# Cross-attention and a ternary feed-forward on one core: attention pairs without loops, weight sums totalled on TensorE, rounding split over two engines

**Trace summary.** The page is one execution under the profiler, slowest core; times in us unless marked ns, Lnnn a source line. Parts: engine busy times, 40 slices in busy tenths (PEclk is TensorE's granted clock), DMA queues, the critical chain, the costliest instruction groups (busy, mean ns, idle before and its releaser), DMA issues. The chain is left out here.

```text
span 2460.4 us, 52723 instructions
## 1 busy us (share of the span) xinstructions
PE 2247.8 (91%) x16336; PEld 1575.7 (64%) x16336; DVE 1851.5 (75%) x4149; ACT 1598.7 (65%) x3326; POOL 1303.7 (53%) x1679
## 2 busy tenths in 40 slices
PE   3599999999899989998999989998999999859999
PEld 1377776767676757775676667676677777634444
DVE  4577777787678767876777768776777777759997
ACT  3567667777577757775666656675666667636666
POOL 4365656565555545555767666765677655300000
PEclk8799999999999999998999989999999999979999
DMA  6455566777677677766676757776776756555555
GB/s 199 106 109 116 117 116 131 133 137 130 115 130 139 128 124 125 141 124 115 123 147 124 136 119 133 145 130 135 122 144 123 139 109 115 111 152 132 139 139 126
DMA packets 920385, 318.47 MB, mean 129 GB/s; under 512 B 865024, under 2 KB 883232, under 8 KB 919840
## 3 DMA queue, kind: packets, MB, share of 16 engines
q1 hardware_dynamic: 920096, 315.00, 65.3%
HBM read 82.48 MB, written 19.40 MB: 41 GB/s over the span
## 5 line engine op out<-in xcount | busy, mean ns | idle before, releaser
L858 DVE TENSOR_TENSOR khat<-keys_ps,krs 128x512 f32<-128x512 f32 (+1 forms) x384 | 263.7, 687 | 330.9 <-POOL krs L1128 330.9
L1134 POOL TENSOR_TENSOR ksplit<-khat,ksplit 128x512 bf16<-128x512 f32 (+1 forms) x384 | 443.9, 1158 | 60.2 <-ACT ksplit L643 58.7
L1125 POOL TENSOR_SCALAR kvar<-kss 128x4 f32<-128x4 f32 (+1 forms) x384 | 80.2, 209 | 616.7 <-DVE kss L848 614.7
L1128 POOL TENSOR_TENSOR krs<-kvar,minus_half 128x4 f32<-128x4 f32 (+1 forms) x384 | 387.3, 1009 | 32.0
L663 ACT ACTIVATE early<-score_ps,nbias,qrs 100x361 f32<-100x361 f32 x512 | 331.0, 652 | 89.2 <-DVE nbias L876 87.3
L672 ACT ACTIVATE psplit<-early,rden 100x361 bf16<-100x361 f32 x512 | 305.7, 597 | 100.7 <-DVE rden L882 99.3
L23 PE MATMUL keys_ps<-wk_split,ctxT 128*128 128x512 bf16 (+1 forms) x768 | 301.1, 392 | 68.6 <-DVE khat L858 51.4
L648 ACT ACTIVATE ksq<-keys_ps 128x512 f32<-128x512 f32 (+1 forms) x384 | 229.0, 597 | 194.8 <-PE keys_ps L25 194.2
L888 DVE SCALAR_TENSOR_TENSOR psplit<-early,rden,psplit 100x361 bf16<-100x361 f32 x512 | 337.2, 668 | 8.8 <-ACT psplit L672 3.7
L643 ACT ACTIVATE ksplit<-khat 128x512 bf16<-128x512 f32 (+1 forms) x384 | 241.1, 628 | 145.4 <-DVE khat L858 123.8
L866 DVE TENSOR_REDUCE nmax<-score_ps 100x1 f32<-100x361 f32 x512 | 269.3, 526 | 44.3 <-PE score_ps L25 44.1
(11 more groups left out here) (136 smaller groups left out, 5334.5 us busy)
## 6 DMA issues: line engine op xcount, KB each, us to landing
w_raw<-in_ffn SPq DMA_DIRECT2D x96, 256.0 KB, 3.0
ctx_raw<-in_ctx SPq DMA_DIRECT2D x31, 256.0 KB, 3.1
xin<-in_x SPq DMA_DIRECT2D x32, 200.0 KB
xres<-in_x SPq DMA_DIRECT2D x32, 200.0 KB
x_rows<-xres SPq DMA_DIRECT2D x32, 200.0 KB
xin<-x_rows SPq DMA_DIRECT2D x25, 256.0 KB, 2.7
xres<-x_rows SPq DMA_DIRECT2D x25, 256.0 KB, 2.8
out<-xres SPq DMA_DIRECT2D x25, 256.0 KB, 2.0
```

Source lines behind the costliest of these rows:

```text
L858: dve.tensor_tensor(khat[0:KV[t], k, :].rearrange("p (h d) -> p h d", h=G), keys_ps[k][0:KV[t], :].rearrange("p (h d) -> p h d", h=G), rs, ...
L1128: pool.tensor_tensor(krs[0:KV[t], k, :], kvar[0:KV[t], k, :], minus_half[0:KV[t], 0:G], ALU.pow).then_inc(krs_done, 1)
L1134: pool.tensor_tensor(ksplit[0:KV[t], t, 1, :], khat[0:KV[t], (u + t) % 2, :], ksplit[0:KV[t], t, 0, :], ALU.subtract).then_inc(k_lo_done, 1)
```

**Timings so far.**

| what | before |
|---|---|
| time, median of 3 runs | 2459.53 us (2455.47 to 2466.48) |
| the profiled execution: time, span | 2462.24 us, 2460.4 us |
| busy: PE, PEld | 2247.8 us (91%), 1575.7 us (64%) |
| busy: DVE, ACT, POOL | 1851.5 (75%), 1598.7 (65%), 1303.7 us (53%) |
| mean granted TensorE clock | 0.962 |
| share of the chain of waits that ended last | PE 10%, the rest under 1%: it covers the second block alone |
| TensorE idle in 627.1 to 755.8 us, longest wait | 7.5 us for DVE's `qvar` |
| TensorE idle in 1141.9 to 1270.6 us, longest wait | 9.6 us for DVE's `khat` |

**Computes.**

```python
# x: (32, 100, 512), ctx: (32, 361, 256); 16 heads of 128
x = x + tanh(g_xattn[0]) * xattn(layernorm(x), ctx, Wq, Wk, Wv, Wo, gq, gk)
x = x + tanh(g_ffn[0]) * ffn(layernorm(x), w_gate, w_up, w_down)

def xattn(h, c, ...):
    q, k, v = heads(h @ Wq), heads(c @ Wk), heads(c @ Wv)
    q, k = rmsnorm(q, gq), rmsnorm(k, gk)
    return merge(softmax(q @ k.T / sqrt(128)) @ v) @ Wo

def weight_quant(w):                      # for each of the three matrices
    scale = clip(mean(abs(w)), 1e-5)
    return clip(round(w / scale), -1, 1) * scale

def ffn(h, w_gate, w_up, w_down):         # bitlinear rounds its input to 8 bits per row
    return bitlinear(silu(bitlinear(h, w_gate)) * bitlinear(h, w_up), w_down)
```

**Change tried.** All 16 pairs are written out, with the pair's number a constant, and the two loops, the semaphore increments that followed waits on a register, and the increments that made those counts positive are gone. The sums are taken in pairs 1 to 6 into one tile of 128x3x16. At the start of pair 7 DVE reduces that to 128x3, TensorE multiplies it with a 128x128 matrix of ones into a bank of `y_ps`, and DVE makes the three scales and their inverses; `w_scale` stays in SBUF for the second block, which before read partial sums back from `w_sums` in DRAM. In pairs 8 to 13 ACT does the first of the three steps of rounding, POOL the other two; POOL's place for the first of a turn's two chunks comes later in its order. Number and size of the chunks stay as they were.

```diff
-    BODY = 2
-    CHUNKS = BODY * UNITS
+    CHUNKS = 16
-    SUM_LOOPS = (1, 1 + MATRICES)
-    TERN_LOOPS = (1 + MATRICES, 1 + 2 * MATRICES)
+    SUM_PAIR, TERN_PAIR = 1, 8
...
# every engine
-            for i in range(SUM_LOOPS[0] * BODY):
-                for u in range(1, UNITS, 2):
-                    two_turns(i, u, False, i % BODY)
-            for loops, job in ((SUM_LOOPS, "sum"), (TERN_LOOPS, "tern")):
-                with eng.Fori(*loops) as j:
-                    for r in range(BODY):
-                        for u in range(1, UNITS, 2):
-                            two_turns(j * BODY + r, u, False, r, j, job)
-            for i in range(TERN_LOOPS[1] * BODY, PAIRS):
-                for u in range(1, UNITS, 2):
-                    two_turns(i, u, i == PAIRS - 1, i % BODY)
+            for i in range(PAIRS):
+                for u in range(1, UNITS, 2):
+                    two_turns(i, u)
...
# SP
+            def load_chunk(i, u):
+                n, m = sum_chunk_of(i, u), tern_chunk_of(i, u)
+                if n is not None and n > 0:
+                    sp.wait_ge(w_summed, n)
+                if m is not None:
+                    sp.wait_ge(w_summed, MATRICES * CHUNKS)
+                    if m > 0:
+                        sp.wait_ge(w_rounded, m)
+                if n is not None or m is not None:
+                    rows, cols = chunk_at(n if m is None else m)
+                    sp.dma_start(w_raw[:, :], w_ffn[rows, cols]).then_inc(w_raw_in, 16)
...
# TensorE, in pair 7, u == 1, ahead of heads_out
+            def weight_totals(i):
+                eng.wait_ge(w_part_done, 1)
+                eng.wait_ge(y_added, i * 2 + 1)
+                pe.matmul(y_ps[0][:, 0:MATRICES], w_ones[:, :], w_part[:, :], start=True,
+                          stop=True).then_inc(w_total_done, 1)
...
# ACT
+            def weight_chunk(i, u):
+                n, m = sum_chunk_of(i, u), tern_chunk_of(i, u)
+                if n is not None:
+                    eng.wait_ge(w_raw_in, (n + 1) * 16)
+                    act.activation(w_raw[:, :], w_raw[:, :], ACT.Abs,
+                                   accum_out=w_abs[:, n // CHUNKS, n % CHUNKS:n % CHUNKS + 1]).then_inc(w_summed, 1)
+                if m is not None:
+                    k = m // CHUNKS
+                    eng.wait_ge(w_raw_in, (MATRICES * CHUNKS + m + 1) * 16)
+                    eng.wait_ge(w_inv_done, 1)
+                    act.activation(w_raw[:, :], w_raw[:, :], ACT.Copy, bias=ROUND,
+                                   scale=w_inv[:, k:k + 1]).then_inc(w_scaled, 1)
...
# POOL
-                pool.tensor_scalar(w_raw[:, :], w_raw[:, :], w_inv[:, 0:1], ROUND, ALU.mult, ALU.add).then_inc(w_scaled, 1)
-                eng.wait_ge(w_scaled, n + 1)
-                eng.sem_inc(pool_passed, 1)
+                    eng.wait_ge(w_scaled, m + 1)
                     pool.tensor_scalar(w_raw[:, :], w_raw[:, :], ROUND + 1.0, ROUND - 1.0,
                                        ALU.min, ALU.max).then_inc(w_clipped, 1)
...
# second block
-            sp.dma_start(parts[:, :, :], w_sums.rearrange("a p -> (a p)").partition_broadcast(P)
-                         .rearrange("q (a p) -> q a p", a=3)).then_inc(parts_in, 16)
...
-            eng.wait_ge(parts_in, 16)
-            dve.tensor_reduce(wtot[:, :], parts[:, :, :], AX_X, ALU.add).then_inc(wtot_done, 1)
-            eng.wait_ge(wtot_done, 1)
-            dve.tensor_scalar(wscale[:, :], wtot[:, :], 1.0 / (F * DM), EPS, ALU.mult, ALU.max).then_inc(wscale_done, 1)
-            eng.wait_ge(wscale_done, 1)
```

More of the change, by code:

```diff
@@ L25, in product, with attention_block @@
     return pe.matmul(out, w_lo, m_hi, start=False, stop=last)
-def attention_block(nc, x, ctx, g_xattn, wq, wk, wv, wo, gq, gk, x1, wk_split, wq_split, w_ffn, w_tern, w_sums):
+def attention_block(nc, x, ctx, g_xattn, wq, wk, wv, wo, gq, gk, x1, wk_split, wq_split, w_scale, w_ffn, w_tern):
     B, SQ, DM = x.shape
@@ L52, in attention_block @@
     PIECE = INNER // 2
-    BODY = 2
     MATRICES, W_COLS = w_ffn.shape[0] // P, w_ffn.shape[1]
-    CHUNKS = BODY * UNITS
+    CHUNKS = 16
     CHUNK = W_COLS // CHUNKS
-    SUM_LOOPS = (1, 1 + MATRICES)
-    TERN_LOOPS = (1 + MATRICES, 1 + 2 * MATRICES)
-    assert TERN_LOOPS[1] < PAIRS // BODY
+    SUM_PAIR, TERN_PAIR = 1, 8
+    assert (TERN_PAIR - SUM_PAIR - 1) * UNITS >= MATRICES * CHUNKS <= (PAIRS - 1 - TERN_PAIR) * UNITS
     ctx_rows = ctx.rearrange("b s d -> (b s) d")
@@ L119, in unit, with sum_chunk_of, tern_chunk_of @@
         return i * UNITS + u
[L123 to L127, removed]
+    def sum_chunk_of(i, u):
+        n = (i - SUM_PAIR) * UNITS + u - 1
+        return n if 0 <= n < MATRICES * CHUNKS else None
+    def tern_chunk_of(i, u):
+        n = (i - TERN_PAIR) * UNITS + u - 1
+        return n if 0 <= n < MATRICES * CHUNKS else None
     def head(i, u, h):
@@ L184, in attention_block @@
         w_raw, w_out = sb("w_raw", [P, CHUNK], F32), sb("w_out", [P, CHUNK], BF16)
-        w_abs, w_abs1 = sb("w_abs", [P, CHUNKS], F32), sb("w_abs1", [P, 1], F32)
-        w_part, w_tot = sb("w_part", [P, P], F32), sb("w_tot", [P, 1], F32)
-        w_scale, w_inv = sb("w_scale", [P, 1], F32), sb("w_inv", [P, 1], F32)
+        w_abs, w_part = sb("w_abs", [P, MATRICES, CHUNKS], F32), sb("w_part", [P, MATRICES], F32)
+        w_ones, w_inv = sb("w_ones", [P, P], F32), sb("w_inv", [P, MATRICES], F32)
         ident, ones = sb("ident", [P, P], F32), sb("ones", [P, 2], F32)
@@ L206, in attention_block @@
         y_ps = [bank(f"y_ps{n}") for n in range(YB)]
-        pool_passed, dve_passed, sp_passed = sem("pool_passed"), sem("dve_passed"), sem("sp_passed")
         w_in = [sem(f"w_in{n}") for n in range(STAGES)]
@@ L233, in attention_block @@
         y_turned, y_added = sem("y_turned"), sem("y_added")
[L234 to L238, removed]
+        w_raw_in, w_summed, w_part_done, w_total_done = (
+            sem(n) for n in ("w_raw_in", "w_summed", "w_part_done", "w_total_done"))
+        w_scale_done, w_inv_done, w_scaled, w_clipped, w_rounded, w_tern_out, w_tern_in = (
+            sem(n) for n in ("w_scale_done", "w_inv_done", "w_scaled", "w_clipped", "w_rounded", "w_tern_out", "w_tern_in"))
         pieces = []
@@ L281, in turn_ctx @@
                     sp.wait_ge(nat_ready, (j * 2 + b) * KVT + t + 1)
-                    sp.sem_inc(sp_passed, 1)
                     sp.dma_start_transpose(ctxT[:, b, :, :, t * P:t * P + rows].rearrange("p a c s -> p (a c) s"),
@@ L332, in _ @@
             turn_probs(-1, UNITS + 1, 0), turn_probs(-1, UNITS + 1, 1)
[L334 to L362, removed]
+            def chunk_at(n):
+                return slice(n // CHUNKS * P, (n // CHUNKS + 1) * P), slice(n % CHUNKS * CHUNK, (n % CHUNKS + 1) * CHUNK)
@@ L364, in load_ternary, with store_chunk @@
+            def store_chunk(i, u):
+                m = tern_chunk_of(i, u)
+                if m is not None:
+                    rows, cols = chunk_at(m)
+                    sp.wait_ge(w_rounded, m + 1)
+                    sp.dma_start(w_tern[rows, cols], w_out[:, :]).then_inc(w_tern_out, 16)
             def load_ternary(u):
@@ L369, in load_ternary @@
                 if u == 4:
-                    sp.wait_ge(w_tern_out, (MATRICES * CHUNKS + 1) * 16)
+                    sp.wait_ge(w_tern_out, MATRICES * CHUNKS * 16)
                     sp.wait_ge(shared_done, use(PAIRS - 1, ("q", UNITS - 5, QD - 1))[0] + 1)
@@ L378, in load_ternary, with turn @@
                     sp.dma_start(dst, w_tern[m * P:(m + 1) * P, cols]).then_inc(w_tern_in, 16)
-            def turn(i, u, last, par, j=None, job=None):
-                if job is not None:
-                    load_chunk(j, i, u, par * UNITS + u - 1, job)
+            def turn(i, u):
+                last, par = i == PAIRS - 1, i % 2
+                load_chunk(i, u)
                 if not last and u == 1:
@@ L399, in turn @@
                     turn_probs(i, u + 1, 0), turn_probs(i, u + 1, 1)
-                if job is not None:
-                    store_chunk(j, i, u, par * UNITS + u - 1, job)
+                store_chunk(i, u)
                 if last:
@@ L410, in turn @@
                             load_x(i + 1, b, xres, xres_in)
-            sp.sem_inc(w_sums_out, 16)
-            sp.sem_inc(w_tern_out, 16)
-            for i in range(SUM_LOOPS[0] * BODY):
+            for i in range(PAIRS):
                 for u in range(1, UNITS + 1):
-                    turn(i, u, False, i % BODY)
-            with sp.Fori(*SUM_LOOPS) as j:
-                for r in range(BODY):
[L420 to L427, removed]
-            for i in range(TERN_LOOPS[1] * BODY, PAIRS):
-                for u in range(1, UNITS + 1):
-                    turn(i, u, i == PAIRS - 1, i % BODY)
+                    turn(i, u)
             sp.wait_ge(w_tern_in, 10 * 16)
@@ L538, in project @@
                     eng.wait_ge(y_added, i * 2 + 1)
+                    if i == TERN_PAIR - 1:
```

(110 more changed lines are left out.)

2 lines of the change are left out of this document (removed).

**Estimate beforehand.** The prediction took TensorE as the attention block's limit, busy 121 of each 129 us. From 2459.5 us it took 65 for loop edges, 9 for rounding and 3 for the second block: 2382 us, between 2362 and 2408.

**After the run.** New time over old: 0.965, so faster.

| what | after |
|---|---|
| time, median of 4 runs | 2374.28 us (2370.08 to 2374.4); the kernel before, 4 runs: 2457.59 us |
| ratio to before, 95% interval | 0.965 (0.9623 to 0.9677) |
| the profiled execution: time, span | 2374.4 us, 2372.6 us |
| busy: PE, DVE | 2221.6 us (94%), 1839.8 us (78%) |
| busy: ACT, POOL | 1614.0 us (68%), 1281.7 us (54%) |

A forecast was written before the change was run, and what follows sets the result against it.

The forecast's parts named there:

- Five pair starts cost 13 us each, 65 in all, and all of it goes: Attention block, ahead of pairs 4, 6, 8, 10 and 12: five loop edges, about 13 us each; writing out removes 65 us.
- The loop's way back is what costs those 13 us: At each loop edge engines arrive at different times, each resumes late and the pipeline refills: about 13 us.
- The first step of rounding, moved to ACT, gives 9 us: Six rounding pairs: moving POOL's first step, 0.97 us a chunk, to ACT, which has room, saves 9 us.
- a third of what the rounding pairs took too much: Six rounding pairs: of some 28 us extra, 9 us go; the rest stays, as POOL still holds up the keys.
- ACT's wait for the chunk would stall the softmax: Rounding pairs: ACT now waits for the chunk's load; if that stalls the softmax, the time nears the upper end, 2408 us.
- The second block starts 3 us sooner: Second block's start: without the 4.17 us read of sums about 3 us go, since x's load and statistics run beside it.
- Straight code might arrive late: Twelve formerly looped pairs: longer code arrives late, each pays 13 us, about 2540 us in all; chance of slower 0.03.

**Why the time fell as forecast, though not for the reason given.**

The kernel went from 2457.6 to 2374.3 us, ratio 0.965 (0.9623 to 0.9677); forecast were 2382 us, between 2362 and 2408. The main cause of the 83 us, about half of them, is that a matrix's sums no longer travel through DRAM between the pairs. With only the three stores and three loads of that trip left out, and the loops kept, the kernel took 2421.7 us, 39 less than before; with only the loops written out, 2441.7, 19 less; with both gone, and the totals made on TensorE, but the rounding whole on POOL, 2392.9, 68 less. Dividing the rounding between ACT and POOL brought the last 18.6. Some 60 of 85 us that pairs 4 to 14 lost were idle time of TensorE; the other 25 were busy time and go with its granted clock, which was 0.97 in these pairs before and 0.99 after: it fell to 1.2 GHz around the long waits.

- **Five pair starts cost 13 us each, 65 in all, and all of it goes.** The size was right: with the rounding left as it was, pairs 4, 6, 8, 10 and 12 took 627.8 us together, against 693.4 before, 65.6 less.
- **The loop's way back is what costs those 13 us.** This step failed. The prediction counted an edge ahead of each of the five pairs, where engines arrive at different times and resume late. The code goes back ahead of four of them alone; ahead of pair 8 one loop ends and the other begins, and pair 8 was the slowest of all, 142.7 us, and 141.7 with the loops written out. With the loops written out alone these five pairs still took 679.1 us, 51 of the 65.6 too much; with loops but no trip 651.3, which is 23.5 too much. Removing either gives 14 and 42 us at these starts, both together 65.6; the 9 us more fit a wait for the one that hides part of the other, as at pairs 10 and 12 the load of the sums was issued behind SyncE's pause at the edge, but no run takes that apart from what else the kernel with both gone does otherwise (the dropped semaphore increments, the sums taken a pair earlier). A loop's turn was two pairs, and so was one matrix, so that both causes stood at the same pair starts; the lengths of pairs 4 and 6 could not tell them apart. The waits of VectorE (24.4 us for the sums that come back) and of SyncE (10.7 us at pair 6 for a store of x's rows) would have.
- **How the trip cost so much.** SyncE issued the 0.5 KB store of the sums, behind it the store of the pair's result, and waited for the latter to land before it loaded the next residual. At pair 6 that wait was 10.7 us, against 2.2 in the changed kernel, and the loads of context and chunk behind it in SyncE's order stood still; POOL waited 9 us for its context, VectorE 8.5 us for POOL, TensorE 7.5 us for VectorE. In the three matrices' first rounding pairs the load of the sums came as SyncE got to it, and VectorE, in its own order, waited 11.7, 6.1 and 6.5 us for it with the keys' work behind it. With only the stores left out the kernel took 2437.0 us, 24 of the trip's 39 less. The Trainium skill, "DMA: Bandwidth & Descriptors", Specifications, says that transfers of under 512 B are done as a read-modify-write; this store writes 4 bytes per partition and took 7.7 to 11.0 us to land, against a median of 2.3 us for the 128 KB stores of `w_tern`. Whether that is the reason no run here shows.
- **The first step of rounding, moved to ACT, gives 9 us.** The mechanism was right, the size was not: it gave 15 to 19, about twice as much. With POOL doing all three steps the six rounding pairs took 768.7 us where the first chunk kept POOL's old place in its order and 772.4 at the later one; with the split they took 752.0. The prediction counted a third of what the rounding pairs took too much, where the split took away 60% or more of it (16.7 to 20.4 of some 28 us), and feared that ACT's wait for the chunk would stall the softmax; ACT's groups show 0.0 us of idle time ahead of that step.
- **The second block starts 3 us sooner.** It was 1.1 us. The read of the sums took 4.17 us in the chain, but the load of x, nearly as late, stood beside it.
- **Straight code might arrive late.** It did not: of the former loop pairs none is slower, and pairs 3 to 7 take 122.3 to 125.0 us.

So the largest term had its size right and its cause wrong, and the other two were off in opposite directions. That the sum held is in part luck: the change takes away both of the things that met at the pair starts. Of a change that only wrote out the loops the same reasoning would have promised 65 us, and 19 would have come.

**What to carry to other kernels.**

When a slow stretch recurs with a loop's turn, list what else happens once a turn before the loop is blamed, and read the waits of the queue engine and of the in-order engines there, not only those of the busiest one. TensorE's waits can cost more than their length, where its clock falls with them. A tiny transfer is not cheap where an engine waits for something issued behind it: a total over partitions is better made on chip, by one product with ones, than sent out and read back. Work on an engine off the critical path (POOL, busy 71% in pairs 10 to 13 while it did all the rounding) can still be worth moving, if what stands behind it in its order feeds the critical one.

**What the runs showed of the hardware.**

Where a hardware loop with a body of two pairs went back to its start, ahead of pairs 4, 6, 10 and 12, SyncE's branch took 0.05 us, and its next instruction, which waits for no semaphore, started 3.0 to 3.8 us later, in the kernel before as with no trip of the sums.

At pair 6, with no trip, 3.9 us passed from the load ahead of the branch to the load behind it (873.3 to 877.2 us), against 0.1 us where the loop was written out. Ahead of pair 8, where the branch is not taken, SyncE went on within 0.1 us, and in the second block's short loop within 0.3 us. GpSimd paused 3.0 to 3.4 us in the loop that rounds, but under 0.3 us in the one that sums, as ScalarE and VectorE did in both. TensorE had 2.3 to 3.2 us at each of the four starts in which nothing released it.

The Trainium skill, "Advanced Engine Details and Errata", Control Flow Timing, gives some 108 ns for a compare-and-branch; where the branch was not taken, 0.1 us passed here from its start to SyncE's next instruction, which agrees. Where it went back, the pause behind it was some thirty times that. The Trainium skill, "Advanced Engine Details and Errata", ISA Cache, states 32 KB of instruction cache, 128 KB on TensorE; whether fetching the loop's first instructions anew makes up the pause no run here shows.

In the middle of a loop's body, pairs 5, 7, 9, 11 and 13 were within 2 us of their counterparts without loops.
